# A third PSUM bank for y, centering in the bank of the sums, and GpSimd adding four pairs of expert products instead of three

### Which function is being tuned?

```python
def _L0_conv_ref(x, w1, w2, mask):
    fft = jnp.fft.fft2(x)
    fs = jnp.fft.fftshift(fft, axes=(-2, -1)) * mask
    enh = jnp.fft.ifft2(jnp.fft.ifftshift(fs, axes=(-2, -1))).real
    y = jnp.sum(enh, axis=(2, 3))
    g = jax.nn.sigmoid(jax.nn.relu(y @ w1.T) @ w2.T)
    return x * g[:, :, None, None]

def _L0_ffn_ref(x, gate_w, gate_b, W1, b1, W2, b2):
    ...
    logits = xf @ gate_w + gate_b
    probs = jax.nn.softmax(logits, axis=-1)
    top2_vals, top2_idx = jax.lax.top_k(probs, 2)
    cw = jnp.zeros((N, Ee)).at[jnp.arange(N)[:, None], top2_idx].add(top2_vals)
    def step(acc, params):
        w1, bb1, w2, bb2, we = params
        h = jax.nn.gelu(xf @ w1 + bb1, approximate=False)
        y = h @ w2 + bb2
        return (acc + we[:, None] * y, None)
    out, _ = jax.lax.scan(step, jnp.zeros_like(xf), (W1, b1, W2, b2, cw.T))
    ...

x = x + _L0_conv_ref(_ln_c(x), ...)      # _ln_c: over channels, eps 1e-6
t = _to_tokens(x)
t = t + _L0_ffn_ref(_ln_t(t), ...)       # _ln_t: over channels, eps 1e-5
return _from_tokens(t, x)
```

### Which lines change?

The bank `cen` becomes a third bank of y, and step s uses bank s modulo 3, so that its second product waits for the evacuation of step s - 3 instead of s - 2. Centering (from pair 2 on) moves to `misc`, with a wait for the squares of the chunk before, and what the first pair kept in `cen` goes to the third bank of y. GpSimd adds all four pairs of a chunk's eight products, where it added three and VectorE took the last two one by one; VectorE joins four sums where it joined five, two slots apart, and the store is one slot later. The slots of nearly all operations of the coming pair are set anew.

```diff
@@ -29,24 +29,24 @@
 GBUF = 4
 WBUF = 3
 XBUF = 3
-SUMMED = (1, 3, 5)
-JOINS = (1, 3, 6, 5, 7)
-JOIN_AT = (7, 9, 10, 11, 12)
-STORE_AT = 13
+SUMMED = (1, 3, 5, 7)
+JOINS = (1, 3, 5, 7)
+JOIN_AT = (7, 9, 11, 13)
+STORE_AT = 14
 
 
 ROUNDS = ((0, 4), (4, 3))
 FIRST_GROUPS = ((0, 1), (1, 2), (3, 4))
 GROUPS = ((0, 4), (4, 3))
 RING = 4
-LEAD = 106
+LEAD = 108
+YBUF = 3
 
 POW1 = ((0, 14), (14, 14), (28, 11), (39, 10))
 POW2 = (((0, 14), (14, 14)), ((0, 11), (11, 10)))
 
 HALF = N // 2
 SPREAD = 4
-SECOND_LATER = 6
 
 
 def groups(r):
@@ -65,24 +65,25 @@
         t0 = BODY * r - LEAD
         for k in range(CH):
             at["load", r, k] = t0 + 2 * k
-            at["center1", r, k] = t0 + 13 + 2 * k
-            at["norm1", r, k] = t0 + 41 + 2 * k
-            at["add1", r, k] = t0 + 58 + 2 * k
-            at["square2", r, k] = t0 + (54 + k if k < 4 else 56 + k)
-            at["norm2", r, k] = t0 + 81 + k
-        for name, when in (("total", 54), ("hidden", 55), ("out", 56), ("gate", 57)):
+            at["center1", r, k] = t0 + (14 + 2 * k if k < 4 else 16 + 2 * k)
+            at["norm1", r, k] = t0 + 42 + 2 * k
+            at["add1", r, k] = t0 + 62 + 2 * k
+            at["square2", r, k] = t0 + (56 + k if k < 4 else 59 + k)
+            at["norm2", r, k] = t0 + 83 + k
+
+        for name, when in (("total", 55), ("hidden", 58), ("out", 60), ("gate", 61)):
             at[name, r, 0] = t0 + when
-        for name, when in (("var1", (20, 26)), ("vstore1", (21, 27)), ("vload1", (24, 29)), ("pow1a", (29, 31)),
-                           ("pow1b", (30, 32)), ("rstore1", (33, 35)), ("repeat1", (34, 36)),
-                           ("var2", (59, 63)), ("vstore2", (60, 64)), ("vload2", (63, 67)), ("combine", (70, 74)),
-                           ("pow2a", (71, 75)), ("pow2b", (72, 76)), ("rstore2", (74, 78)), ("repeat2", (75, 79)),
-                           ("logits", (85, 90)), ("turn_l", (86, 91)), ("weights", (95, 105)), ("turn_w", (97, 107)),
-                           ("wstore", (98, 108))):
+        for name, when in (("var1", (22, 30)), ("vstore1", (23, 31)), ("vload1", (26, 34)), ("pow1a", (31, 39)),
+                           ("pow1b", (32, 40)), ("rstore1", (35, 42)), ("repeat1", (36, 43)),
+                           ("var2", (62, 66)), ("vstore2", (63, 67)), ("vload2", (66, 70)), ("combine", (73, 77)),
+                           ("pow2a", (74, 78)), ("pow2b", (75, 79)), ("rstore2", (77, 81)), ("repeat2", (78, 82)),
+                           ("logits", (88, 94)), ("turn_l", (90, 96)), ("weights", (99, 111)), ("turn_w", (100, 112)),
+                           ("wstore", (101, 113))):
             for i, w in enumerate(when):
                 at[name, r, i] = t0 + w
         for n in range(8):
-            at[f"route{n}", r, 0] = t0 + 87 + n
-            at[f"route{n}", r, 1] = t0 + 96 + n
+            at[f"route{n}", r, 0] = t0 + 91 + n
+            at[f"route{n}", r, 1] = t0 + 103 + n
     for r in range(PAIRS):
         for k in range(CH):
             at["repeat", r, k] = BODY * r + NE * k + (-12 if k else -7)
@@ -91,7 +92,10 @@
 
     for name, r, i in list(at):
         if r == 1 and name not in ("repeat", "store", "norm1") and at[name, r, i] > BODY - LEAD + 40:
-            at[name, r, i] += SECOND_LATER
+            sooner = name in ("logits", "turn_l") or i == 0 and (name in ("weights", "turn_w", "wstore")
+                                                                 or name.startswith("route"))
+            at[name, r, i] += 4 if sooner else 8 if name in ("turn_w", "wstore") else 6
+    at["var2", 1, 1], at["vstore2", 1, 1] = 21, 22
     for k in range(CH):
         at["norm1", 1, k] = 3 + k
     for k in range(RING):
@@ -106,10 +110,10 @@
     for name, slots in (("rows1", (-103,)), ("spread1", (-99,)), ("total", (-91,)), ("hidden", (-90,)), ("out", (-89,)),
                         ("gate", (-88,)), ("rows2", (-87,)), ("combine_rows", (-86,)), ("fold", (-83,)),
                         ("spread2", (-82,)), ("norm2", (-81, -79, -79, -76, -74, -68, -68)),
-                        ("logits", (-80, -76, 6)), ("turn_l", (-78, 0, 7)),
-                        ("turn_ahead", (-73,)), ("weights", (-69, 3, 16)), ("turn_w", (1, 4, 18)),
-                        ("spread_w", (1, 1, 5, 5)), ("wstore", (1, 4, 18)), ("repeat", (2, 5, 6, 18, 20)),
-                        ("route0", (-77, 1, 8)), ("route1", (-76, 1, 9)), ("route2", (-75, 1, 10)),
+                        ("logits", (-80, -76, 6)), ("turn_l", (-78, 0, 8)),
+                        ("turn_ahead", (-73,)), ("weights", (-69, 3, 16)), ("turn_w", (1, 4, 17)),
+                        ("spread_w", (1, 1, 5, 5)), ("wstore", (1, 4, 17)), ("repeat", (2, 5, 6, 18, 20)),
+                        ("route0", (-77, 1, 9)), ("route1", (-76, 1, 9)), ("route2", (-75, 1, 10)),
                         ("route3", (-74, 1, 11)), ("route4", (-73, 2, 12)), ("route5", (-72, 2, 13)),
                         ("route6", (-71, 2, 14)), ("route7", (-70, 2, 15))):
         for i, slot in enumerate(slots):
@@ -218,8 +222,7 @@
         sel_b, sel_c, sel_d = (scratch[:, i, 0:62] for i in range(9, 12))
 
         z = ctx.enter_context(nc.psum_tensor("z", [128, 2, IMG, 512], fp32))
-        y = ctx.enter_context(nc.psum_tensor("y", [128, 2, 512], fp32))
-        cen = ctx.enter_context(nc.psum_tensor("cen", [128, 512], fp32))
+        y = ctx.enter_context(nc.psum_tensor("y", [128, YBUF, 512], fp32))
         misc = ctx.enter_context(nc.psum_tensor("misc", [128, 512], fp32))
 
         v1_rows = nc.dram_tensor("v1_rows", (2, IMG * RING * N), fp32, kind="Internal").ap()
@@ -312,10 +315,10 @@
 
 
         def early_bank(k):
-            return z[:, k // 2, k % 2, 0:N] if k < 4 else y[:, k - 4, 0:N] if k < 6 else cen[:, 0:N]
+            return z[:, k // 2, k % 2, 0:N] if k < 4 else y[:, k - 4, 0:N]
 
         def center1_bank(r, k):
-            return early_bank(k) if r == 0 else early_bank((6, 5, 4, 0, 1, 2, 3)[k]) if r == 1 else cen[:, 0:N]
+            return early_bank(k) if r == 0 else early_bank((6, 5, 4, 0, 1, 2, 3)[k]) if r == 1 else misc[:, 0:N]
 
         def square_of(k):
 
@@ -334,7 +337,7 @@
             return 1 if group_no(r, gi) == 1 else G * groups(r)[gi][1] * NE // 128
 
         def spread_w_bank(e):
-            return cen if e % 2 else misc
+            return y[:, 2, :] if e % 2 else misc[:]
 
         block = ctx.enter_context(nc.Block())
 
@@ -579,7 +582,7 @@
                     for k in range(CH):
                         if k == 4:
                             act.wait_ge(rows2_psum, 3)
-                            nc.scalar.activation(u_row, cen[:, 0:HALF], ACT.Square).then_inc(mean_squared, 1)
+                            nc.scalar.activation(u_row, y[:, 2, 0:HALF], ACT.Square).then_inc(mean_squared, 1)
                         nc.scalar.activation(wy[:, k, :], xs[:, 0, k, :], ACT.Copy, scale=gate[:, 0:1]
                                              ).then_inc(gated, 1)
                 for r, k in due(m, "center1") + due(m, "take1"):
@@ -738,7 +741,7 @@
                     else:
                         dve.wait_ge((wb_first, wb_second)[j][e // 2], 32)
                     dve.wait_ge(y_ready, s + 1)
-                    nc.vector.scalar_tensor_tensor(out=wy[:, e, :], in0=y[:, e % 2, 0:N], scalar=b2t[:, e:e + 1],
+                    nc.vector.scalar_tensor_tensor(out=wy[:, e, :], in0=y[:, s % YBUF, 0:N], scalar=b2t[:, e:e + 1],
                                                    in1=wb[:, j % WBUF, e, :], op0=ALU.add, op1=ALU.mult
                                                    ).then_inc(wy_ready, 1)
 
@@ -923,6 +926,9 @@
 
             def misc_free(m):
                 for back in range(m - 1, FIRST - 1, -1):
+                    for r, k in due(back, "center1"):
+                        if r > 1:
+                            return pe.wait_ge(sq1_ready, nth(r, k))
                     for r, _ in due(back, "rows1"):
                         return pe.wait_ge(rows1_ready, 1)
                     for r, q in due(back, "var1"):
@@ -943,13 +949,7 @@
                     for r, gi in due(back, "turn_w"):
                         return pe.wait_ge(wt_ready, group_no(r, gi))
                     for _, e in due(back, "spread_w"):
-                        return pe.wait_ge(w_spread, e + 1 if spread_w_bank(e) is misc else e)
-
-            def cen_free(r, k):
-                if (r, k) == (2, 0):
-                    return pe.wait_ge(w_spread, SPREAD)
-                pe.wait_ge(xc_ready, nth(r, k) - 1)
-                pe.wait_ge(sq1_ready, nth(r, k) - 1)
+                        return pe.wait_ge(w_spread, e + 1 if e % 2 == 0 else e)
 
             def rows_of(k, h):
 
@@ -1018,7 +1018,7 @@
                     pe.wait_ge(xn_ready, CH)
                     sum_rows(misc[:, 0:HALF], sel_b, square_of).then_inc(rows2_psum, 1)
                     sum_rows(misc[:, HALF:2 * HALF], sel_c, square_of).then_inc(rows2_psum, 1)
```

(14 more changed lines are left out.)

### Where does the old version spend its time?

The page is one execution under the profiler, slowest core; times in us unless marked ns, Lnnn a source line. Parts: engine busy times, 40 slices in busy tenths (PEclk is TensorE's granted clock), DMA queues, the critical chain, the costliest instruction groups (busy, mean ns, idle before and its releaser), DMA issues.

```text
span 990.7 us, 14612 instructions
## 1 busy us (share of the span) xinstructions
PE 910.3 (92%) x4644; PEld 318.9 (32%) x4644; DVE 646.5 (65%) x1237; ACT 552.3 (56%) x736; POOL 453.7 (46%) x411
## 2 busy tenths in 40 slices
PE   7678996879999899989999999998998899999997
PEld 3333332323333333323332333333332233333332
DVE  5458644856478665786559764686647966776565
ACT  4445663546645566556655566556664555555553
POOL 0432476226572286523783256632756229432322
PEclk9879997989999999999999999999999999999999
DMA  6048776298767777596786887667775967758640
GB/s 167 3 114 208 156 167 157 75 215 199 162 154 167 188 178 170 127 216 164 166 180 141 191 201 156 151 149 188 180 166 132 200 140 160 159 135 201 156 113 19
DMA packets 52929, 155.21 MB, mean 157 GB/s; under 512 B 25712, under 2 KB 41592, under 8 KB 45944
## 3 DMA queue, kind: packets, MB, share of 16 engines
q1 hardware_dynamic: 52856, 154.31, 67.9%
HBM read 138.78 MB, written 15.50 MB: 156 GB/s over the span
## 4 chain that ended last, share of the span: by engine, by line
PE 44%; POOL 19%; issue 17%; DVE 13%; DMA 4%; ACT 1%; POOLq 0%; SPq 0%; DVEq 0%; ACTq 0%
PE y L1142 18%; PE z L1000 18%; POOL r L525 5%; DVE wy L741 5%; POOL wy L557 5%; POOL xs L551 4%; POOL r L499 3%; DMA vt<-v_rows 3%; DVE x L822 3%; DMA wb<-w_rows 1%; DVE xs L883 1%; PE misc L1036 1%; PE z L1128 1%; PE misc L1039 1%; PE misc L1074 1%
## 5 line engine op out<-in xcount | busy, mean ns | idle before, releaser
L575 ACT ACTIVATE g<-z,b1t 128x896 f32<-128x896 f32 x448 | 432.7, 1004 | 322.2 <-PE z L1000 321.9
L741 DVE SCALAR_TENSOR_TENSOR wy<-y,b2t,wb 128x448 f32<-128x448 f32 x448 | 303.1, 679 | 287.3 <-PE y L1142 282.2
L1142 PE MATMUL y<-g,w 128*64 128x448 f32 x1792 | 396.8, 558 | 12.7 <-DVE wy L741 12.4
L1000 PE MATMUL z<-xs,w1c 64*128 64x448 f32 x1792 | 402.8, 568 | 2.5 <-ACT g L575 2.5
L557 POOL TENSOR_TENSOR wy<-wy 128x448 f32<-128x448 f32 x168 | 212.0, 1265 | 391.2 <-DVE wy L741 390.2
L1000 PEld LDWEIGHTS z<-xs,w1c 64*128 64x128 f32 x1792 | 155.5, 187 | 245.5 <-issue 181.9
L822 DVE TENSOR_TENSOR x<-x,wy 128x448 f32<-128x448 f32 x280 | 179.4, 641 | 18.1 <-POOL wy L557 17.9
L1142 PEld LDWEIGHTS y<-g,w 128*64 128x64 f32 x1792 | 110.5, 137 | 247.8 <-issue 159.9
L499 POOL TENSOR_TENSOR r<-vt,neg_half 128x14 f32<-128x14 f32 (+2 forms) x28 | 66.3, 2372 | 30.4 <-DMA vt<-v_rows 30.4
L525 POOL TENSOR_TENSOR r<-vt,neg_half 128x14 f32<-128x14 f32 (+2 forms) x28 | 71.0, 2536 | 1.1
L551 POOL TENSOR_TENSOR xs<-x,rb 128x448 f32<-128x448 f32 x49 | 55.6, 1144 | 5.1 <-DMA rb<-r_rows 5.1
(11 more groups left out here) (140 smaller groups left out, 382.5 us busy)
## 6 DMA issues: line engine op xcount, KB each, us to landing
wb<-w_rows SPq DMA_DIRECT2D x108, 896.0 KB, 10.4
x<-in_x_dram SPq DMA_DIRECT2D x56, 224.0 KB, 4.8
rb<-r_rows SPq DMA_DIRECT2D x28, 448.0 KB, 5.3
out_dram<-x SPq DMA_DIRECT2D x56, 224.0 KB, 7.9
rb<-r_rows SPq DMA_DIRECT2D x28, 336.0 KB, 5.2
wb<-w_rows SPq DMA_DIRECT2D x12, 224.0 KB, 4.3
v_rows<-vr SPq DMA_DIRECT2D x56, 7.0 KB
v_rows<-vr SPq DMA_DIRECT2D x56, 5.2 KB
```

The source lines that it names most:

```text
L575: nc.scalar.activation(g[:, m % GBUF, :, :], z[:, m % 2, :, 0:N], ACT.Gelu, bias=b1t[:, e:e + 1]).then_inc(gelu_done, 1)
L741: nc.vector.scalar_tensor_tensor(out=wy[:, e, :], in0=y[:, e % 2, 0:N], scalar=b2t[:, e:e + 1], in1=wb[:, j % WBUF, e, :], op0=ALU.add, op ...
L1000: last = nc.tensor.matmul(z[:, s % 2, i, 0:N], w1c[part, e, :], xs[part, r % XBUF, k, :], start=True, stop=True)
L1142: last = nc.tensor.matmul(y[i * C:(i + 1) * C, s % 2, 0:N], w2[:, e, :], g[:, s % GBUF, i, :], start=True, stop=True)
```

### How long did it take before?

| | |
|---|---|
| time, median of 3 runs (lowest to highest) | 997.92 us (991.99 to 998.75) |
| the profiled execution: time, span | 992.83 us, 990.7 us |
| TensorE busy (mean granted clock 0.975 of full) | 910.3 us, 92% of the span |
| VectorE busy | 646.5 us, 65% |
| ScalarE busy | 552.3 us, 56% |
| GpSimd busy | 453.7 us, 46% |
| chain that ended last, by engine | TensorE 44%, GpSimd 19%, issue 17%, VectorE 13%, DMA 4% |

### What was expected?

The prediction took TensorE to bound the kernel, with gains only from its waits. From 997.9 us it subtracted 37 us of waits and added 9 us of costs, giving 970 us, range 960 to 988.

### Faster or slower?

New time over old: 0.9538, so faster.

The changed kernel took 948.62 us (median of 4 runs, 947.43 to 952.95) beside 995.36 us of the kernel before (991.99 to 998.75): a ratio of 0.9538, with a 95% interval of 0.9487 to 0.959.

A forecast was written before the change was run, and what follows sets the result against it.

The forecast's parts named there:

- a gain of 28 us: Whole kernel: 37 us of TensorE waits removed, less 9 us taken back for added costs.
- What bounds the kernel: TensorE, busy 910.3 of 990.7 us; any gain must come out of its waits, about 40 us.
- the five waits that the prediction named: On TensorE: squeeze 14.2 us, y's evacuation 10.2, second variance sums 5.2, turn of the logits 3.9, logits 3.5; together 37.
- The matmuls themselves stay: On TensorE: the change can only remove waits; the matmul work, within 910.3 us busy, remains.
- The squeeze, priced at 14.2 us: TensorE's hidden product waiting for VectorE's ydc, 14.2 us; its sum is now due three slots ahead instead of one.
- The third bank, priced at 10.2 us: On TensorE: y's 10.2 us of waits for VectorE's evacuation are answered by waiting for the evacuation three back.
- I take 9 us back: Allowance of 9 us for GpSimd's 56 more adds, centering's waits, weights' rows written nearer their use, and a later last chunk.
- VectorE's relief of 36 us: On VectorE: 56 joins of 641 ns are dropped, 36 us.

### Why was the prediction right in its direction and too small?

It forecast 970 us (960 to 988) from a gain of 28 us; the kernel took 948.6 us, and 45.1 us lie between the two profiled spans. Those 45.1 us are, from the records: 32.7 us less of TensorE's idle time, 6.5 us less lost at half clock (it was busy at half clock for 34.7 us before and 21.7 us after; half of the 13.0 us), and 5.9 us that remain of its busy time. Against the 28 us of the forecast that is 12.4 us more in busy time and 4.7 us more in idle time.

- **What bounds the kernel: right.** TensorE's waits were the place to look. Of the 37 us in the five waits that the prediction named, 35.7 us went.
- **"The matmuls themselves stay": the step that failed.** The sum took TensorE's busy time as fixed and priced each wait at its own length. Busy time fell by 12.4 us with the same 4644 matmuls. One part is the clock. Behind a wait of 7.8 us for GpSimd's scaling before the change the granted clock stood at its half level for 10 us, and eight matmuls took 3.15 us instead of 1.72; with shorter waits in the changed kernel that stretch shrank to 3.4 us. (Of the 6.5 us some 1.9 lie ahead of the first step, where half-clock time differs from run to run.) The Trainium skill bears on this in "TensorE: Matmul & The Clock Gate", section "What's actually happening": throttled is the default and activity releases it. The trace agrees, at 0.50 of full clock over the stretch with that wait. On the same page the Trainium skill, section "Terms", prices throttled time at about that time times (1 - K/N), K/N being the share of the clock that is passed; an estimate by it would be half of 49.2 - 28.8 us, 10 us, and the measured busy time at half clock gives 6.5, since part of the half-clock time passed while TensorE was idle anyway. The other part, 5.9 us, goes with the waits of y, each of which cuts eight matmuls in a row (1.72 us) into twice four (0.97 us each) and so adds 0.22 us that count as busy: they fell from 31 to 4, and 27 times 0.22 us is 5.9. The runs bear this out. With everything changed but the slots, y never waits for its evacuation, and this part is 5.4 us though TensorE still waits 59 times (77 before); with the new slots alone y waits 20 times, and it is 3.1 us.
- **The squeeze, priced at 14.2 us: mis-sized.** It is the largest single piece. With only its sum put back beside its product the changed kernel took 975.3 us instead of 948.9: 26.4 us for 11.6 us of waits in the steady pairs (14.2 us in all). In the profiled executions TensorE's idle time grew by 13.3 us and the lost clock by 11.3 us; but only 4.9 us of lost clock lie right behind these waits, behind three of the seven. Some 3 us lie ahead of the first step, where half-clock time differs from run to run, and the rest behind waits for other engines. So the squeeze is worth some 18 us by what was shown, and the rest of the 26.4 us is open.
- **The third bank, priced at 10.2 us: near that at most, and only together with the slots.** With y in two banks the changed kernel took 956.4 us, 7.5 us more, though the intervals of the ratios overlap (0.9568 to 0.9666 and 0.9538 to 0.9618); its waits on TensorE were 6.6 us longer. But the third bank and the fourth pair add with the old slots took 994.9 us, a ratio of 1.0012 to before (known to some 4 us, by which the stretch ahead of the first step differed): y waited for no evacuation, and the squeeze, the logits and the centering in its shared bank waited 9.3 us longer instead. A wait taken from a chain that meets another wait a few slots on is only moved.
- **"I take 9 us back": too much.** GpSimd's 56 more adds cost about what was said (its busy time rose by 71.7 us, that of the adds by 77.9), yet VectorE waited 9.1 us for its sums instead of 17.9. What came back on TensorE is 4.3 us, z waiting for Gelu. One reading behind the 9 us was short: the weights' rows are written one slot nearer to their use for the first half of a pair, but three slots nearer for the second; VectorE waits 4.0 us for them instead of 3.0. With the adds and joins put back the kernel took 956.4 us, so the adds helped rather than hurt, by an amount that the runs leave between nothing and about 10 us.
- **VectorE's relief of 36 us: mis-sized.** Its busy time fell by 19.3 us, only 5.1 of them in the joins, which took 778 ns each instead of 641, and 11.4 in the gate-and-add of the coming pair (677 ns instead of 911). What that is worth in time lies within the same margin of nothing to about 10 us.

The main cause of the measured gain is the new slots of the small products: with them alone the kernel took 962.0 us beside 993.5 of before, 31.5 of some 45 us, and without them the rest of the change brought nothing (994.9 us). They put more slots between a result and the small product that needs it, and TensorE, which works in order, no longer stops there: with them alone its idle time fell from 80.4 to 50.1 us, and its busy time stayed (910.0 us). The third bank and the fourth add bring the other 13 us, on top of the slots and with some chance in them (4.3 of the 16.4 us between the profiled spans lie ahead of the first step). The shorter busy time comes with them: the slots alone leave y waits of up to 3.2 us, with half clock behind the longest.

### What carries over to other kernels?

On an engine that is bound and works in order, look first at the small products that stand one slot behind their source: moving them a slot or two further away gave most of the gain here. Price a wait on TensorE at more than its length, as the granted clock can fall behind it: here 14.2 us of waits had 4.9 us of lost clock right behind them, after three waits of seven, and of five waits alike (1.9 us) only one was followed by half clock. And before counting on another buffer, look for the next wait in the same chain: the third bank and the fourth add brought nothing with the old slots and 13 us with the new ones.

### What did the runs show of the hardware that was not expected?

VectorE's add of two SBUF operands is slowed by GpSimd's large work beside it. Of the 224 joins after the change the 107 that overlap no GpSimd operation take 615 ns on average and the 42 that overlap only its small ones 616; the 75 that overlap one of its adds or scalings of 128x448 take 1102, up to 1927 (worked out from the starts and lengths in the trace). Before, 59 of 280 overlapped such a large one, at 743 ns. That is why 56 joins fewer saved 5 us and not 36. The evacuation of y, with one tensor in PSUM and one in SBUF, shows nothing of it: 678 ns without and 679 ns with overlap in the changed kernel run again.

Which engine pays hangs on which began first, as the gate-and-add of the coming pair shows, also with two SBUF operands. Before the change 13 of its 49 began during a GpSimd add and took 1561 ns; the 21 beside which a GpSimd add began later took 675, as when alone. In the changed kernel a GpSimd add begins beside 39 of them, always later: they take 676 ns, and these GpSimd adds 1512 ns instead of the 1161 of adds that overlap no such VectorE work.

The Trainium skill states this in "SBUF — State Buffer", section "Who interferes with whom": a VectorE instruction with two SBUF inputs contends with a GpSimd instruction that reads SBUF; one with at most one such input, outside the two-port modes, doesn't. The trace agrees for the joins, the gate-and-add and the evacuation.
